# A sliding-window attention branch on one core: four 128-column score groups with turned probabilities, against banded 32x32 scores made twice

## The diff under test

The scores for the maximum are made only where the band is: 64 tiles of 32 rows by 64 keys, four banks wide, each with a contraction of 8 partitions. One reduction gives all 16 maxima per row and writes them, negated, as a ninth column of every head beside q; k has a one in that column. q is turned a second time with that column, and the scores are made a second time, keys on the partitions, already less their maximum. Two exponentials of 128x1024 go over them, and the result is the operand of the value product without a turn. All of it uses one PSUM tile of four banks, `wide_ps`. `kT` is no longer block diagonal and is copied by one ScalarE instruction; `small_exp` and `small_in` move to the same item's turn.

```diff
-        kT = sb("kT", [P, GROUPS, GROUP, P])
+        kT = sb("kT", [P, GROUPS, WINDOW + P])
-        scores = [ps(f"scores{n}", [P, GROUP, P]) for n in range(2)]
-        pT_ps, oT_ps = ps("pT_ps", [P, GROUP, P]), ps("oT_ps", [P, GROUPS, P])
+        wide_ps = ps("wide_ps", [P, GROUP, 512])
...
+            pool.memset(qk_pad[:, 1, :, HD:HD + 1], 1.0).then_inc(s.setup, 1)
...
-            def score(b, g):
+            def score(b):
                 pe.wait_ge(s.qT_ready, b + 1)
                 pe.wait_ge(s.kT_ready, b + 1)
+                pe.wait_ge(s.oT_out, b)
+                for n in range(GROUP):
+                    pe.matmul(wide_ps[:, n, 0:GROUPS * 2 * WINDOW].rearrange("p (g k) -> p g k", g=GROUPS), G.ident_bf[:],
+                              spread(G.band_mask[:, 0:2 * WINDOW], 1, GROUPS), start=True, stop=False, skip_group_check=True)
+                for g in range(GROUPS):
+                    for turn in range(GROUP):
+                        for n in range(GROUP):
+                            i = (n + turn) % GROUP
+                            mm = pe.matmul(wide_ps[lane(i), n, g * 2 * WINDOW:(g + 1) * 2 * WINDOW], qT[lane(n, HD), g, lane(i)],
+                                           kT[lane(n, HD), g, i * WINDOW:(i + 2) * WINDOW], start=False, stop=True, skip_group_check=True)
+                mm.then_inc(s.scored, 1)
+            def turn_shifted(b):
+                pe.wait_ge(s.maxed, b + 1)
+                for g in range(GROUPS):
+                    mm = pe.transpose(in_ps[:, g * P:(g + 1) * P], chunk(qk_pad[:, 0], g), G.ident[:])
+                mm.then_inc(s.q2_ps, 1)
+            def score_turned(b):
+                for n in range(GROUP):
+                    pe.matmul(wide_ps[:, n, :], G.window_mask[:], spread(G.ident_bf[:], 1, GROUPS), start=True, stop=False,
+                              skip_group_check=True)
+                pe.wait_ge(s.q2_ready, b + 1)
+                for g in range(GROUPS):
+                    for n in range(GROUP):
+                        mm = pe.matmul(wide_ps[:, n, g * P:(g + 1) * P], kT[lane(n), g, WINDOW:], q2T[lane(n), g, :],
+                                       start=False, stop=True, skip_group_check=True)
+                mm.then_inc(s.scoredT, 1)
+            def mix(b):
                 pe.wait_ge(s.v_ready, b + 1)
+                pe.wait_ge(s.exped, 2 * (b + 1))
+                for g in range(GROUPS):
+                    for n in range(GROUP):
+                        mm = pe.matmul(wide_ps[lane(n), 0, g * P:(g + 1) * P], v_aug[:, g * GROUP + n, :], probs[:, n, g, :],
+                                       start=True, stop=True, skip_group_check=True)
+                mm.then_inc(s.mixed, 1)
...
             def body(b, first, last):          # TensorE
-                score(b, 0)
+                score(b)
                 importance(b)
-                (pv, turn_p, score of the four groups, laid between the rest)
+                turn_back(b - 1); turn_shifted(b); score_turned(b); turn_x(b + 1)
+                pick(b); project(b + 1); turn_small(b - 1); mix(b); turn_o(b - 1)
+                turn_q(b + 1); turn_k(b + 1); score_small(b); out_project(b - 1); compress(b + 1)
...
+            def kT_out(b):                     # ScalarE
+                act.wait_ge(s.kT_ps, b + 1)
+                act.copy(kT[:, :, WINDOW:], pick_ps[:].rearrange("p (g t) -> p g t", t=P)).then_inc(s.kT_ready, 1)
+            def q2_out(b):
+                act.wait_ge(s.q2_ps, b + 1)
+                act.copy(q2T[:].rearrange("p g t -> p (g t)"), in_ps[:]).then_inc(s.q2_ready, 1)
+            def exps(b, half):
+                act.wait_ge(s.scoredT, b + 1)
+                banks = slice(half * GROUP // 2, (half + 1) * GROUP // 2)
+                act.activation(probs[:, banks].rearrange("p n g t -> p n (g t)"), wide_ps[:, banks], ACT.Exp).then_inc(s.exped, 1)
+            body: q2_out(b); exps(b, 0); xT_out(b + 1); exps(b, 1); smallT_out(b - 1); oT_out(b); new_values(b + 1);
+                  gate_exp(b + 1); o_out(b - 1); qT_out(b + 1); kT_out(b + 1); small_exp(b)
...
+            def row_max(b):                    # VectorE
+                dve.wait_ge(s.scored, b + 1)
+                shift = qk_pad[:, 0, :, HD].rearrange("p (g n) -> p n g", n=GROUP)
+                dve.tensor_reduce(shift, wide_ps[:, :, 0:GROUPS * 2 * WINDOW].rearrange("p n (g k) -> p n g k", g=GROUPS), AX.X, ALU.max,
+                                  negate=True).then_inc(s.maxed, 1)
+            body: compressed(b); row_max(b); choose(b); normalise(b - 1); norm_x(b - 2); small_out(b - 1); picked_out(b);
+                  qkv_out(b + 1); gate_out(b + 1); small_in(b); residual(b - 1)
```

More of the change, by code:

```diff
@@ L141, in over_batch_ahead, with over_batch_aged @@
     body(n - 1, False, 0)
+def over_batch_aged(eng, n, body):
+    body(0, 0, False)
+    body(1, 1, False)
+    with eng.Fori(2, n - 1) as b:
+        body(b, 2, False)
+    body(n - 1, 2, True)
 def over_quads(eng, n, body):
@@ L182, in layer0_attention @@
         qk_pad = sb("qk_pad", [P, 2, H, SLOT])
-        qT = sb("qT", [P, GROUPS, P])
-        kT = sb("kT", [P, GROUPS, GROUP, P])
+        qT, q2T = sb("qT", [P, GROUPS, P]), sb("q2T", [P, GROUPS, P])
+        kT = sb("kT", [P, GROUPS, WINDOW + P])
         v_new, v_aug = sb("v_new", [P, P]), sb("v_aug", [P, H, SLOT])
-        nmax = sb("nmax", [P, GROUPS, GROUP])
-        probs = sb("probs", [P, GROUPS, GROUP, P])
-        pT = sb("pT", [P, 2, GROUP, P])
+        probs = sb("probs", [P, GROUP, GROUPS, P])
         oTp = sb("oTp", [P, GROUPS, P])
@@ L219, in layer0_attention, with lane @@
         back3 = tail_ps[:, :].rearrange("p (h d) -> p h d", d=SLOT)
+        def lane(n, rows=SLOT):
+            return slice(n * SLOT, n * SLOT + rows)
         block = stack.enter_context(nc.Block())
@@ L257, in v_out @@
                 pool.wait_ge(s.v_new, b + 1)
-                pool.wait_ge(s.pv_done, GROUPS * b)
+                pool.wait_ge(s.mixed, b)
                 pool.tensor_tensor(v_aug[:, :, 0:HD], v_new[:].rearrange("p (h d) -> p h d", d=HD),
@@ L267, in block_diagonal @@
                 for g in range(GROUPS):
-                    last = pool.tensor_tensor(ks_bd[:, g], spread(ks[:, g, :], 1, GROUP), spread(G.c_own_slot[:], 2, SLOT), ALU.mult)
+                    last = pool.tensor_tensor(ks_bd[:, g], spread(ks[:, g, :], 1, GROUP), spread(G.c_own_row[:], 2, SLOT), ALU.mult)
                 last.then_inc(s.ks_ready, 1)
@@ L306, in turn_x @@
                 pe.wait_ge(s.xs_ready, b + 1)
-                pe.wait_ge(s.k_half, b)
+                pe.wait_ge(s.q2_ready, b)
                 pe.transpose(in_ps[:, 0:P], xs[:], G.ident[:]).then_inc(s.xT_ps, 1)
@@ L330, in score @@
                 pe.wait_ge(s.qT_ready, b + 1)
-                pe.wait_ge(s.k_half, b + 1)
                 pe.wait_ge(s.kT_ready, b + 1)
[L333 to L346, removed]
-                pe.wait_ge(s.v_ready, b + 1)
[L348 to L352, removed]
+                pe.wait_ge(s.oT_out, b)
@@ L376, in compress @@
             def compress(b):
-                pe.wait_ge(s.qkg_ready, b + 1)
                 pe.wait_ge(s.kT_ready, b + 1)
@@ L403, in score_small @@
                 for g in range(GROUPS):
-                    mm = pe.matmul(small_ps[:, g * P:(g + 1) * P], qT[:, g, :], ks_bd[:, g, :, :].rearrange("p j k -> p (j k)"),
+                    mm = pe.matmul(small_ps[:, g * P:(g + 1) * P], q2T[:, g, :], ks_bd[:, g, :, :].rearrange("p j k -> p (j k)"),
                                    start=False, stop=True, skip_group_check=True)
@@ L412, in turn_small @@
                 mm.then_inc(s.smallT_ps, 1)
-            pe.wait_ge(s.setup, 15)
+            pe.wait_ge(s.setup, 16)
             turn_x(0)
@@ L421, in body @@
             def body(b, first, last):
-                score(b, 0)
+                score(b)
                 importance(b)
                 if not first:
-                    pv(b - 1, 2)
-                    turn_p(b - 1, 3)
+                    turn_back(b - 1)
+                turn_shifted(b)
+                score_turned(b)
                 if not last:
                     turn_x(b + 1)
-                score(b, 1)
-                if not first:
-                    pv(b - 1, 3)
                 pick(b)
@@ L434, in body @@
                     project(b + 1)
[L435 to L440, removed]
                 if not first:
                     turn_small(b - 1)
-                score(b, 3)
-                score_small(b)
+                mix(b)
+                if not first:
+                    turn_o(b - 1)
                 if not last:
                     turn_q(b + 1)
[L447 to L450, removed]
                     turn_k(b + 1)
+                score_small(b)
                 if not first:
                     out_project(b - 1)
-                turn_p(b, 2)
                 if not last:
@@ L459, in _ @@
             b = NB - 1
-            pv(b, 2)
```

(78 more changed lines are left out.)

11 lines of the change are left out of this document (4 added, 7 removed).

## What the kernel has to compute

```python
HD, WIN, SCALE = 8, 32, 1 / sqrt(8)          # H = 16 heads, 128 rows in a batch item as run here
q = _rope(x @ Wq, HD); k = _rope(x @ Wk, HD); v = x @ Wv
...
sw = jnp.einsum('bhsd,bhtd->bhst', q4, k4) * SCALE
wmask = (cols <= rows) & (cols > rows - WIN)
a_win = _masked_softmax(sw, wmask[None, None])
out_win = jnp.einsum('bhst,bhtd->bhsd', a_win, v4)
g = jax.nn.softmax(x @ Wg + bg, axis=-1)
out = g[..., 0:1] * out_comp + g[..., 1:2] * out_sel + g[..., 2:3] * out_win
return out @ Wo + bo
```

## Baseline

| what | value |
|---|---|
| median of 3 runs | 2451.22 us |
| profiled execution, its own time | 2451.47 us |
| its span | 2449.7 us |
| PE / DVE / ACT / POOL busy over the span | 85% / 63% / 40% / 23% |
| VectorE row maxima `a_nmax`, whole program | 87.5 us, 128 of 684 ns |
| ScalarE exponentials `a_probs`, whole program | 146.1 us, 512 of 370 ns |
| TensorE scores `a_scores` from `a_kT`, `a_qT` | 131.8 us busy, 256 of 596 ns |

### One profiled run, no edit

How to read it: one execution, slowest core, us unless ns; L and a number is a source line. 1 busy time by engine, 2 the same in 40 slices (tenths; PEclk the granted TensorE clock), 3 DMA queues, 4 the chain that set the end, 5 groups by cost and what they waited for, 6 DMA issues and landing times. The chain is left out here.

```text
span 2449.7 us, 65475 instructions
## 1 busy us (share of the span) xinstructions
PE 2073.8 (85%) x25517; PEld 1488.0 (61%) x25518; DVE 1540.6 (63%) x4382; ACT 977.1 (40%) x2122; POOL 570.6 (23%) x1125
## 2 busy tenths in 40 slices
PE   2877887777789999986859999999888884999967
PEld 1555554555478888874646777777677773545435
DVE  1888888888746666672375666666545553666626
ACT  1444444444434444431103444434244551444422
POOL 1112121112111222221140111111122224555512
PEclk9999999999999999997889999999899995999989
DMA  6000000000010000002240000000000000000000
GB/s 232 1 0 0 0 0 0 0 0 0 1 44 2 7 7 5 5 6 59 76 124 1 0 0 0 0 0 0 1 1 0 0 1 1 1 0 0 0 1 34
DMA packets 30681, 37.41 MB, mean 15 GB/s; under 512 B 9195, under 2 KB 22164, under 8 KB 30088
## 3 DMA queue, kind: packets, MB, share of 16 engines
q1 hardware_dynamic: 28552, 32.28, 3.9%
q0 software_dynamic: 2048, 4.00, 0.6%
HBM read 27.03 MB, written 9.44 MB: 15 GB/s over the span
## 5 line engine op out<-in xcount | busy, mean ns | idle before, releaser
L500 ACT ACTIVATE a_probs<-a_scores,a_nmax 128x128 f32<-128x128 f32 x512 | 146.1, 370 | 226.4 <-DVE a_nmax L597 224.1
L1088 DVE RECIPROCAL x_rden<-x_den 128x256 f32<-128x256 f32 x64 | 112.2, 1753 | 62.9 <-ACT x_den L1035 60.6
L1729 DVE RECIPROCAL t_rden<-t_den 128x256 f32<-128x256 f32 x64 | 112.0, 1749 | 54.0 <-ACT t_den L1691 54.0
L336 PE MATMUL a_scores<-a_kT,a_qT 128*128 128x512 f32 x256 | 131.8, 596 | 0.0
L1530 POOL TENSOR_TENSOR t_rstd<-t_mv,g_consts 128x1 f32<-128x1 f32 x32 | 33.5, 1048 | 399.5 <-DVE t_mv L1744 399.5
L2197 DVE TENSOR_REDUCE f_q_pad<-f_rows_ps 128x16 f32<-128x2048 f32 x32 | 73.4, 2293 | 75.9 <-PE f_rows_ps L1979 75.9
L1900 POOL TENSOR_TENSOR f_gain<-f_gain,g_consts 128x20 f32<-128x20 f32 x32 | 114.1, 3567 | 2.5
L2103 ACT ACTIVATE f_probs<-f_cols_ps 128x1024 f32<-128x1024 f32 x64 | 62.0, 1021 | 82.4 <-PE f_cols_ps L1997 82.4
L597 DVE TENSOR_REDUCE a_nmax<-a_scores 128x4 f32<-128x512 f32 x128 | 87.5, 684 | 3.1 <-PE a_scores L336 1.5
L2103 ACT ACTIVATE x_probs<-x_cols_ps 77x1024 f32<-77x1024 f32 x64 | 61.8, 1014 | 53.4 <-PE x_cols_ps L2002 53.4
L592 DVE COPY a_kT<-a_in_ps 32x256 f32<-32x256 f32 x128 | 53.8, 420 | 44.6 <-PE a_pick_ps L325 43.3
(11 more groups left out here) (431 smaller groups left out, 5677.6 us busy)
## 6 DMA issues: line engine op xcount, KB each, us to landing
g_m_w<-in_m_w SPq DMA_DIRECT2D x2, 2048.0 KB, 18.0
expert_slots<-x_zero SPq DMA_DIRECT2D x8, 320.0 KB
m_tok<-expert_slots SPq DMA_DIRECT2D x8, 320.0 KB, 3.1
expert_results<-m_res SPq DMA_DIRECT2D x8, 320.0 KB, 2.4
g_x<-in_x SPq DMA_DIRECT2D x4, 512.0 KB, 5.6
m_fc_mix<-in_f_fc_mix SPq DMA_DIRECT2D x8, 256.0 KB
m_pj_mix<-in_f_pj_mix SPq DMA_DIRECT2D x8, 256.0 KB
m_pj_s<-in_f_pj_s SPq DMA_DIRECT2D x8, 256.0 KB
```

The source lines that it names most:

```text
L336: pe.matmul(scores[g % 2][:], qT[:, g, :], kT[:, g], start=False, stop=True, skip_group_check=True).then_inc(scored[g], 1)
L500: last = act.activation(probs[:, g, j, :], scores[g % 2][:, j, :], ACT.Exp, bias=nmax[:, g, j:j + 1])
L1088: dve.reciprocal(rden[:, PAIR * u:PAIR * (u + 1), :], den[:, PAIR * u:PAIR * (u + 1), :]).then_inc(inverted[u], 1)
L1729: dve.reciprocal(rden[:, PAIR * h:PAIR * (h + 1), :], den[:, PAIR * h:PAIR * (h + 1), :]).then_inc(inverted[h], 1)
```

## Forecast, written ahead of the run

No engine was taken as full: each item was one serial chain, legs of 5.5, 1.5, 1.3, 3.1, 4.3 and 1.2 us, 17.6 with hand-offs. Saving 1.5 us over 32 items, about 48 us, gave 2404 us, range 2366 to 2440.

## Measured

New time over old: 0.9686, so faster.

The changed kernel takes 2378.55 us (median of 4 runs, 2361.58 to 2381.4) against 2450.4 us for the kernel before on the same chip (2447.8 to 2459.62). The ratio is 0.9686, 95% interval 0.9633 to 0.9739, about 72 us less.

What follows compares the result with a forecast made beforehand.

Steps and rivals of the forecast that it cites:

- Direction: The whole kernel: faster, with chance 0.80, against 0.11 for within 0.5% and 0.09 for slower.
- first mechanism: Changed attention: VectorE loses reductions and copies, falls from near 16 to about 10.7 us an item and stops being the limit.
- 1.5 us an item and 48 us in all: Changed attention: the saving forecast from an item of about 19.2 us falling to about 17.6 us, over 32 items.
- the leg from the small scores to the reduction: Part of the item's serial chain: 4.3 us of scores, then 1.2 us of reduction.
- 4.3 us of TensorE's scores: Chain ahead of the reduction: first scores, with the 64 small float32 tiles (128 instructions) estimated at 3.6 to 4.2 us.
- 1.5, 1.3 and 3.1 us: Chain after VectorE's work: small branch's turn and value product; ScalarE's copies; next q, k and small scores.
- VectorE's 5.5 us: Chain from one reduction's end: 5.5 us of VectorE work until the small branch is ready.
- hand-offs of 0.7 us: Waits between engines in the item's chain, taking its sum from 16.9 to about 17.6 us.
- the prediction's own 17.6 us: Changed attention: forecast length of one item, from one reduction's end to the next, hand-offs included.
- TensorE's part of the item: Changed attention: TensorE gains little; near 7.3 us of issue time goes and again about 7 us comes.
- strongest way to slower: Tiny tiles cost 50 ns or more an instruction instead of 30, item 20 us, kernel about 2480 us; slower has chance 0.09.
- 6.5 us taken off and 1.2 us added: VectorE an item: four reductions, three copies and four key copies go, 6.5 us; one 1024-element reduction comes, 1.2 us.

## Looking back

### Why the prediction was right, and where its sum was not

The time forecast was 2404 us, range 2366 to 2440; 2378.55 was measured. Direction and first mechanism hold: VectorE's work shrinks, the four rounds become one chain, and the item gets shorter. The forecast of 1.5 us an item and 48 us in all was too small (2.5 us and 72 us). The chain it was added up from had a wrong leg and legs that were too long, and it left out a fall of TensorE's clock, which works the other way.

**The main cause of the gain** is VectorE's work in the item, 16.18 us before and 11.92 us after, together with an order that lets it through: at full clock the item fell from 19.32 to 15.15 us, 4.17 us for 4.26 us of VectorE work. VectorE holds 10.24 us of the 15.15 us chain of a full-clock item (the reduction 1.21, the work behind it 5.12, the work ahead of the next one 3.91), TensorE 4.74. With VectorE's work alone cut by 2.6 us in the old order of four rounds (maxima over every fourth key, smaller copies), the item fell by 1.33 us only. That the new order let the rest through is read from the chain; no run had the new order with the old VectorE work. And in the new order, extra work at two places elsewhere did nothing to a full-clock item: the small score tiles issued twice, 1.24 us more TensorE work, gave 15.16 us; sixteen exponentials instead of two, 1 us more of ScalarE, gave 15.17 us.

**The step that failed: the leg from the small scores to the reduction.** The prediction said that VectorE would stop being the limit and put 4.3 us of TensorE's scores into the chain, 3.6 to 4.2 us of them for the 64 small tiles, priced from tiles of 8 by 128 in another stage (32 instructions in 1.13 us). The tiles took 1.48 us, with their masks 2.0 us, and were not in the chain at all: they ended 1.3 us before VectorE came to the reduction. What stood in their place was 3.91 us of VectorE's own work on the small branch, the layer norm and the compressed keys, which the sum did not have. These two misses nearly cancel, 4.3 against 3.9 us, and that is luck. The rest of the sum was too long: 1.5, 1.3 and 3.1 us for the small branch's turn and the value product, the copies, and the next q, k and small scores, 5.9 us together, took 4.74 us; VectorE's 5.5 us took 5.12; hand-offs of 0.7 us took 0.17. So a full-clock item came to 15.15 us where 17.6 us were forecast. The subtraction was off as well: an item before was 19.33 us, so the prediction's own 17.6 us gives 1.7 us an item and about 55 us.

TensorE's part of the item fell from 15.40 to 13.16 us at full clock, where the prediction held it at about the same. Its strongest way to slower, 50 ns an instruction, was far off on the same count: it is about 10 ns for each further one. The Trainium skill, "TensorEngine Tiling (Array Packing)", section Key Properties, says that different tiles of the array can load weights and multiply in parallel, which this agrees with.

**What the prediction left out: TensorE's clock.** It took full clock for granted because all of the stage ran at it before. In the changed kernel the granted clock is 0.80 to 0.86 from 100 to 500 us, and the mean item is 16.81 us instead of 15.15: 1.66 us, by 32 items about 53 us given back. In an item of 17.1 us the clock falls around TensorE's wait of 1.45 us ahead of the reduction's end, and the turn of the shifted q and the second scores run at half clock (1.06 and 2.09 us instead of 0.66 and 1.17). They are on the path then: the way from the reduction to the value product takes 8.93 us instead of 6.98.

What makes the clock fall stays open. More TensorE work went with a higher clock and less with a lower one: with the small tiles issued a second time, which fills the wait to 0.20 us, the clock was 0.92, the mean item 15.74 us and the kernel 2362.37 us; with four mask products taken out, which opens a second wait of 0.68 us, it was 0.75, 18.12 us and 2419.39 us. The idea that dense work had lowered the clock is refuted by the second of these. The Trainium skill, "TensorE: Matmul & The Clock Gate", Part 1, says that the default state is throttled and activity releases the throttle; these two runs agree in direction. But the length of the wait doesn't decide by itself. The kernel before waits for 1.51 us in each item and ran at 1.00; the changed kernel with its first scores made for all 128 keys waits for 1.32 and 1.23 us and ran at 0.90; with sixteen exponentials the wait is 1.45 us as in the change and the clock was 0.89; and with the tiles twice the clock still fell in 15 of 25 items, behind 0.20 us.

**VectorE and ScalarE.** VectorE was forecast at 10.7 us and measured at 11.92. The reduction of 1024 elements took 1.21 us as forecast, and the exponentials 1.02 and 1.04. The loss was overrated by 1 us: VectorE's busy time fell by 4.26 us, where 6.5 us taken off and 1.2 us added make 5.3.

**Outside the changed stage** 15 us came back that the prediction did not have: the changed attention saves 85.1 us of the span and the rest takes 15.0 us more, with the same code. Of these, 6.4 us are one hardware loop of VectorE of 32 scalings behind the mixture of experts, whose turns take 0.73 us instead of 0.53; shown at the end. Another 8.8 us lie in the cross-attention of layer 1 (285.6 against 294.4 us), with a granted clock of 0.92 before and 0.89 after. This part is not tied to the change: over the profiles of all eight kernels it took 285.3 to 294.5 us, 291.4 us (clock 0.90) in the kernel before with VectorE made lighter and 287.3 us (0.92) in the change with the tiles twice. What sets the clock there was not tested.

That the forecast was inside its range thus rests in part on errors that offset each other: the full-clock item was forecast 2.45 us too long, and the clock that it took for granted cost 1.66 us an item.

### What to carry to other kernels

In a stage where engines hand work to each other in one fixed order, count each engine's queue to the point where the disputed result is read: work that ends before its reader's queue gets there costs nothing, and work taken off the engine whose queue comes last is worth its full length only if the order lets it through. When a change alters TensorE's work, look at the granted clock before and after, and count the item at full clock and at the clock that it got: here the two differ by 1.66 us, and products that are off the path at full clock are on it at half. Taking TensorE work out can cost more than it saves (41 us here). Adding some off the path may pay: the kernel with the tiles twice had the higher clock and a median 16 us lower, but the two intervals overlap. Price small tiles from tiles of the same shape in both dimensions, not from wider ones.

### What the runs showed of the hardware

**Products on tiles of 32 by 32 came 9.7 ns apart.** 128 matmul instructions with 8 rows of contraction, 32 columns of weights and 64 moving columns in float32 took 1.48 us, and 256 of them 2.72 us: 9.7 ns for each further one. Of the tiles of 8 by 128, in the changed kernel with its first scores made for all 128 keys, 32 took 1.17 us with their fill, 37 ns each, where 128 of the small ones took 1.48 us with theirs, 12 ns each. The Trainium skill, "TensorEngine Tiling (Array Packing)", section Instruction Overhead, gives each matmul about 60 cycles of overhead, an estimated 25 ns at 2.4 GHz; the measured 9.7 ns between instructions on different tiles is less than half of that, and the measurement decides.

**Less TensorE work, lower clock.** Score products cut to a quarter of their columns in the kernel before: clock from 1.00 to 0.80, time 3.8% up. Four mask products left out of the changed kernel: clock from 0.80 to 0.75, 41 us more. 128 instructions added: clock from 0.80 to 0.92. It is not a rule of TensorE's work alone: with the same TensorE work and sixteen exponentials for two the clock was 0.89 instead of 0.80.

**A loop of identical instructions ran at two speeds.** VectorE's 32 scalings of x, one in a turn of a hardware loop, the same source lines in all kernels. Timelines of the kernel before, of the change, and of the kernel before with VectorE made lighter:

```profile
1275.38 0.35 DVE L1474 TENSOR_SCALAR g_x<-g_x,m_mv,m_rstd  x1 [0.18 <-issue]
1275.91 0.35 DVE L1474 TENSOR_SCALAR g_x<-g_x,m_mv,m_rstd  x1 [0.18 <-issue]
```

```profile
1195.50 0.34 DVE L1449 TENSOR_SCALAR g_x<-g_x,m_mv,m_rstd  x1 [0.38 <-issue]
1196.22 0.35 DVE L1449 TENSOR_SCALAR g_x<-g_x,m_mv,m_rstd  x1 [0.38 <-issue]
```

```profile
1238.36 0.35 DVE L1474 TENSOR_SCALAR g_x<-g_x,m_mv,m_rstd  x1 [0.18 <-issue]
1238.89 0.35 DVE L1474 TENSOR_SCALAR g_x<-g_x,m_mv,m_rstd  x1 [0.18 <-issue]
```

The instruction takes 0.35 us in each; the idle time before it is 0.18 or 0.38 us and waits for nothing that the profile shows. All kernels made from the one before have 0.53 us a turn, and all made from the change 0.73 us, so it goes with the program and not with the run. That it is a matter of where the loop's code lies was not tested.
